# Reading plain weight quarters from the weights in later passes, on a seven-product block matmul chain

**Trace summary.** The page is one execution under the profiler, slowest core; times in us unless marked ns, Lnnn a source line. Parts: engine busy times, 40 slices in busy tenths (PEclk is TensorE's granted clock), DMA queues, the critical chain, the costliest instruction groups (busy, mean ns, idle before and its releaser), DMA issues.

```text
span 4840.6 us, 83917 instructions; the slowest of 8 cores (4822.8 to 4840.6 us)
## 1 busy us (share of the span) xinstructions
PE 4759.0 (98%) x29264; PEld 2668.7 (55%) x29264; DVE 2491.2 (51%) x3381; ACT 1453.4 (30%) x2547; POOL 616.0 (13%) x1170
## 2 busy tenths in 40 slices
PE   8999999999999999999999999999999999999999
PEld 4455556555555555555555555555555555555555
DVE  5774433556744336577343365773433657734334
ACT  5431122154311222543112225431222254312211
POOL 1021121111111111111111111111111111111110
PEclk9999999999999999999999999999999999999999
DMA  8998889966575558565755585657555856575556
GB/s 154 199 138 162 136 130 140 167 169 178 105 159 108 110 105 166 158 178 104 159 108 107 105 167 159 178 105 160 107 105 105 174 155 174 106 161 105 105 105 140
DMA packets 212805, 672.44 MB, mean 139 GB/s; under 512 B 23856, under 2 KB 52656, under 8 KB 212400
## 3 DMA queue, kind: packets, MB, share of 16 engines
q0 software_dynamic: 166144, 566.31, 60.5%
q1 hardware_dynamic: 46112, 100.68, 7.4%
q10 hardware_dynamic: 144, 0.09, 0.0%
HBM read 1065.44 MB, written 62.91 MB: 233 GB/s over the span
## 4 chain that ended last, share of the span: by engine, by line
PE 92%; DMA 4%; DVE 1%; issue 1%; ACT 0%; SPq 0%; DVEq 0%; POOL 0%; ACTq 0%; POOLq 0%
PE PS L646 70%; PE PS L597 18%; PE PS L517 2%; DMA raw<-wts 2%; PE PS L739 2%; DMA wc<-zL 1%; DMA part<-t 0%; DMA wc<-wsum 0%; DMA zB<-x 0%; PE PS L499 0%; PE PS L699 0%; DVE wsum L929 0%; PE PS L719 0%; DMA t<-xf 0%; DMA part<-smb 0%
## 5 line engine op out<-in xcount | busy, mean ns | idle before, releaser
L379 POOL DMA_DIRECT2D raw<-wts x817 | 435.2, 535 | 3616.4 <-PE PS L646 2967.4
L964 DVE TENSOR_TENSOR Vb<-PS,Vb 128x416 f32<-128x416 f32 (+1 forms) x180 | 105.3, 585 | 1034.8 <-ACT Vb L1393 1021.7
L929 DVE TENSOR_TENSOR wsum<-raw 128x2048 bf16<-128x2048 bf16 x360 | 426.9, 1219 | 61.1 <-DMA raw<-wts 57.7
L597 PE MATMUL PS<-zG,raw 128*128 128x416 bf16 (+1 forms) x2336 | 445.1, 338 | 1.5 <-DVE wsum L858 0.7
L597 PE MATMUL PS<-zJ,raw 128*128 128x416 bf16 (+1 forms) x2112 | 415.1, 337 | 4.4 <-ACT wsum L1315 4.1
L1393 ACT ACTIVATE Vb<-PS 128x416 f32<-128x416 f32 (+1 forms) x180 | 92.3, 513 | 909.1 <-PE PS L646 897.7
L597 PEld LDWEIGHTS PS<-zG,raw 128*128 128x128 bf16 x2336 | 227.7, 98 | 184.4 <-issue 5.8
L646 PE MATMUL PS<-zB,wsum 128*128 128x416 bf16 (+1 forms) x1600 | 293.4, 336 | 8.0 <-ACT Vb L1393 8.0
L646 PE MATMUL PS<-zG,raw 128*128 128x416 bf16 (+1 forms) x1600 | 296.5, 338 | 4.5 <-DMA raw<-wts 4.5
L597 PEld LDWEIGHTS PS<-zJ,raw 128*128 128x128 bf16 x2112 | 205.7, 98 | 168.1 <-issue 9.5
L646 PE MATMUL PS<-zC,wsum 128*128 128x416 bf16 (+1 forms) x1600 | 293.6, 336 | 4.6 <-DVE Ub L971 4.4
(11 more groups left out here) (213 smaller groups left out, 6916.7 us busy)
## 6 DMA issues: line engine op xcount, KB each, us to landing
raw<-wts POOLq DMA_DIRECT2D x817, 512.0 KB, 9.0
raw<-wc POOLq DMA_DIRECT2D x224, 512.0 KB, 4.5
wc<-wts POOLq DMA_DIRECT2D x96, 128.0 KB, 13.8
zK<-x SPq DMA_DIRECT2D x24, 512.0 KB, 9.0
zK<-wts POOLq DMA_DIRECT2D x15, 512.0 KB, 20.3
smb<-xf SPq DMA_DIRECT2D x16, 416.0 KB, 4.9
t<-xf SPq DMA_DIRECT2D x16, 416.0 KB, 6.8
part<-smb SPq DMA_DIRECT2D x16, 416.0 KB, 6.8
```

Source lines behind the costliest of these rows:

```text
L379: g.dma_start(out=raw[:, n % NRAW, :], in_=source(u)).then_inc(wl[n % NRAW], 16)
L597: mm = pe.matmul(out=PS[:, bank, 0:Th], lhsT=wt[:, k * P:(k + 1) * P], rhs=rhs, start=(m in OPENS and k == 0), stop=(k == 3), skip_group_c ...
L929: v.tensor_tensor(out=wsum[:, WS_SLOT[name], :], in0=a, in1=b, op=op).then_inc(d_ws, 1)
L964: v.tensor_tensor(out=Vb[:, 0:Th], in0=PS[:, 3, 0:Th], in1=Vb[:, 0:Th], op=ALU.add).then_inc(d_22, 1)
```

**Timings so far.**

| what | before |
|---|---|
| time, median of 3 runs | 5125.26 us (4844.53 to 5529.88) |
| the profiled execution's own time, and its span | 4842.19 us, 4840.6 us |
| TensorE matmul busy | 4759.0 us, 98% of the span |
| VectorE, ScalarE, GpSimd busy | 51%, 30%, 13% |
| chain that ended last | 92% TensorE, 4% DMA, 1% VectorE |
| mean granted TensorE clock of the eight cores | 0.997 to 0.999 |
| issue to landing, median: f32 weight loads; bf16 loads of the stored tensor | 9.0 us; 4.5 us |
| 96 copies from weights to the stored tensor | 128 KB each, 13.8 us |

**Task.**

```python
xn = layernorm(x)                                   # 1024 features
q, k, v = split(xn @ Wqkv.T + bqkv)                 # 16 heads of 64
o = softmax(mask + scale * q @ k.T) @ v             # 64 prompt positions at a time on this kernel's layout
attn = o @ Wproj.T + bproj
h = silu(xn @ w1.T * w1_s) * (xn @ w2.T * w2_s)     # w1, w2: 4096 x 1024
h = gelu(h @ h1.T * h1_s)                           # h1, h2: 4096 x 4096
h = gelu(h @ h2.T * h2_s)
out = x + attn + h @ w3.T * w3_s                    # w3: 1024 x 4096
```

**Modification.** The stored tensor now holds only the sums (32 units of 512 KB, written as whole rows of one unit). The 96 copies are gone. In later passes a load reads plain quarters of several weight units out of the f32 weights; a ring of the same six slots holds them beside the units of sums. The sums are laid out anew in SBUF, two quarters M6/M7 and two M5/M3 together, and VectorE makes the second block's sums of a step in another order between its other work. In the first pair of each layer the product M2 is cut after 10 or 15 of its 16 parts, and M6 is done before the rest of it. Attention's projection has a third tile for its residual. The first weight loads wait for other x tiles than before. For a group of 64 tokens the two halves of the values are done side by side, in one bank. Some ScalarE work at the end of the steps and of a layer changes places, and the order of some VectorE sums at the layers' ends does too.

```diff
+def _later_units():
+    out = [("c", "M1", 3)]
+    for s in range(4, 20, 2):
+        out += [("c", "M2", s), ("c", "SA", s), ("c", "SB", s), ("c", "M2", s + 1), ("c", "SA", s + 1),
+                ("c", "M4", s), ("c", "SB", s + 1)]
+    return out
...
-            + [("b", i) for i in range(32)] * (t == 0) + [("c", i) for i in range(56)] * (t > 0)
+            + [("b", i) for i in range(32)] * (t == 0) + _later_units() * (t > 0)
...
     if g == 0:
-        return [(0, "M1"), (0, "M7"), (0, "M2"), (0, "M6"), (1, "M1"), (0, "M5"), (0, "M3"), (0, "M4")]
+        return [(0, "M1"), (0, "M7"), (0, "M6"), (0, "M2"), (0, "M5"), (1, "M1"), (0, "M3"), (0, "M4")]
...
-    rest = (smb[:, 0:TM], t1b[:, :].bitcast(F32))
+    rest = (smb[:, 0:TM], t1b[:, :].bitcast(F32), antb[:, :].bitcast(F32))
...
                 elif kind == "c":
-                    s, w, m = BLOCKS[4 * i + 3]
-                    g.wait_ge(p_s, s_at(t, s, w, m))
+                    s = u[2]
+                    last = {"M1": (s + 1, "M1"), "SA": (s, "M7"), "SB": (s, "M3"), "M4": (s + 1, "M4"),
+                            "M2": (s + 1, "M1") if s < 19 else (s, "M2")}[i]
+                    g.wait_ge(p_s, s_at(t, last[0], 1, last[1]))
...
-            def quarter(i):
...
-                g.dma_start(out=wc_d[n // 4, :, 512 * (n % 4):512 * (n % 4 + 1)],
-                            in_=wts[U_B + u, :, 512 * q:512 * (q + 1)]).then_inc(wq, 16)
+            def later(u, slot):
+                _, kind, s = u
+                j = 2 * (s - 4)
+                done = wl[slot]
+                def plain(at, lo, hi, q):
+                    g.dma_start(out=raw[:, slot, at:at + 512 * (hi - lo)].rearrange("p (u c) -> p u c", c=512),
+                                in_=wts[U_B + lo:U_B + hi, :, 512 * q:512 * (q + 1)].rearrange("u p c -> p u c")
+                                ).then_inc(done, 16)
+                if kind == "M1":
+                    plain(0, j + 2, j + 4, 0)
+                elif kind == "M2":
+                    plain(0, j, j + 2, 1)
+                    if s < 19:
+                        plain(1024, j + 2, j + 4, 0)
+                elif kind == "M4":
+                    plain(0, j, j + 4, 3)
+                else:
+                    g.dma_start(out=raw[:, slot, :], in_=ws_d[j + (kind == "SB"), :, :]).then_inc(done, 16)
...
-                if 2 <= n < 8:
-                    g.wait_ge(x0[n - 2], 16)
+                if n in (2, 3):
+                    g.wait_ge(x0[n + 2], 16)
...
-                if t == 0 and u[0] == "L" and u[3] == "A22":
...
-                        for i in range(q, q + 3):
-                            quarter(i)
...
+                if gs == 64:
...
+                    for k in range(CH):
+                        for c in range(2):
+                            mm = pe.matmul(out=PS[64 * c:64 * c + 64, 4 + n % 3, 0:512],
+                                           lhsT=zw[J_][:, k, off:off + gs],
+                                           rhs=raw[:, slot_of(t, ("v", 2 * c + k // 4)),
+                                                   (k % 4) * 512:(k % 4 + 1) * 512],
+                                           start=(k == 0), stop=(k == CH - 1), tile_position=(0, 64 * c),
+                                           skip_group_check=True)
...
-            def first_three(t, L):
...
+            def first_four(t, L):
+                part = 10 if L else 15
+                done, before = (a_g, lambda o, j: g_at(t, L - 1, j, o)) if L else (d_h0, lambda o, j: h_at(t, j, o))
+                w1 = weights(t, L, 0, "M1")
+                bank_free(t, L, 0, "M1")
+                pe.wait_ge(done, before("21", 14))
+                chain(t, L, 0, "M1", w1, 0, 15)
+                w2 = weights(t, L, 0, "M2")
+                bank_free(t, L, 0, "M2")
+                chain(t, L, 0, "M2", w2, 0, part)
+                pe.wait_ge(done, before("11", 15))
+                chain(t, L, 0, "M1", w1, 15, 16).then_inc(p_m, 1)
+                product(t, L, 0, "M7")
+                product(t, L, 0, "M6")
+                pe.wait_ge(done, before("21", 15))
+                chain(t, L, 0, "M2", w2, part, 16).then_inc(p_m, 1)
```

More of the change, by code:

```diff
@@ L27, with _values @@
 GBASE = [sum(len(g) for g in GROUPS[:t]) for t in range(NT)]
-VBASE = [2 * b for b in GBASE]
+def _values(t):
+    n, last = len(GROUPS[t]), GROUPS[t][-1][1] == 64
+    return [(0, g) for g in range(n)] + [(1, g) for g in range(n - last)]
+V_SEQ = [_values(t) for t in range(NT)]
+VBASE = [sum(len(V_SEQ[i]) for i in range(t)) for t in range(NT + 1)]
 NRAW = 6
@@ L49, in _layer_units, with _dmas @@
     return out
+def _later_units():
[4 more added lines that the diff above has]
+    return out
+def _dmas(u):
+    return 2 if u[:2] == ("c", "M2") and u[2] < 19 else 1
 def _units(t):
     return ([("v", i) for i in range(4)] + [("qk", i) for i in range(8)]
-            + [("b", i) for i in range(32)] * (t == 0) + [("c", i) for i in range(56)] * (t > 0)
+            + [("b", i) for i in range(32)] * (t == 0) + _later_units() * (t > 0)
             + _layer_units(0) + _layer_units(1) + _layer_units(2))
@@ L59 @@
 UNIT_AT = {x: i for i, x in enumerate(UNITS)}
+FILLS = [sum(_dmas(UNITS[j][1]) for j in range(i % NRAW, i + 1, NRAW)) for i in range(len(UNITS))]
 WEIGHT = {"M1": "A11", "M2": "A12", "M3": "S4", "M4": "A22", "M5": "S1", "M6": "S2", "M7": "S3"}
@@ L162, in build_nc @@
     smb = sb("smb", [P, 1024], F32)
-    ant = sb("ant", [P, 1024], BF16)
+    antb = sb("ant", [P, 4 * HM], BF16)
+    ant = antb[:, 0:1024]
     raw = sb("raw", [P, NRAW, 2048], BF16)
@@ L231, in build_nc @@
         a_si, d_h0 = sem("a_si"), sem("d_h0")
-        d_wc, wq = sem("d_wc"), sem("wq")
+        d_wc = sem("d_wc")
         sw = [sem("sw%d" % i) for i in range(4)]
@@ L252, in loaded @@
             n = UNIT_AT[t, u]
-            return wl[n % NRAW], 16 * (n // NRAW + 1)
+            return wl[n % NRAW], 16 * FILLS[n]
         def pair(t, L, g):
@@ L283, in ngr, with sum_room, block_sum @@
             return len(GROUPS[t])
[L285 to L301, removed]
+        def sum_room(s, m):
+            return 2 * ((s + 1) % 2) + (m in ("M5", "M3"))
+        def block_sum(s, w, m):
+            o = 512 * (w + 2 * (m in ("M7", "M3")))
+            r = sum_room(s, m)
+            if r == 0:
+                return smb[:, :].bitcast(BF16)[:, o:o + 512]
+            if r == 1:
+                return zl[:, o:o + 512]
+            if r == 2:
+                return wsf[:, 6144 + o:6656 + o]
+            return zl[:, 2048 + o:2560 + o] if o < 1024 else ant[:, o - 1024:o - 512]
         def u_buf(s, w):
@@ L309, in x_buf @@
         def x_buf(w):
-            return fb[:, 6 + w, :]
+            return fb[:, 6, :] if w else Xb[:, :]
         @block.gpsimd
@@ L372, in _ @@
                     slot_free(*UNITS[n - NRAW])
-                if 2 <= n < 8:
-                    g.wait_ge(x0[n - 2], 16)
-                if t == 1 and u == ("c", 0):
+                if n in (2, 3):
+                    g.wait_ge(x0[n + 2], 16)
+                if t == 1 and u == ("c", "M1", 3):
                     for i in range(4):
-                        g.wait_ge(sw[i], 64 * 8)
-                    g.wait_ge(wq, 16 * 96)
-                g.dma_start(out=raw[:, n % NRAW, :], in_=source(u)).then_inc(wl[n % NRAW], 16)
-                if t == 0 and u[0] == "L" and u[3] == "A22":
-                    q = PBASE[u[1]] + u[2]
-                    if not 7 <= q <= 10:
-                        q = 3 * (q if q < 7 else q - 4)
-                        for i in range(q, q + 3):
-                            quarter(i)
+                        g.wait_ge(sw[i], (32 if i == 3 else 16) * 8)
+                if u[0] == "c":
+                    later(u, n % NRAW)
+                else:
+                    g.dma_start(out=raw[:, n % NRAW, :], in_=source(u)).then_inc(wl[n % NRAW], 16)
                 if u[0] == "pj":
@@ L412, in load_res @@
                     s.wait_ge(d_tr, GBASE[t] + ngr(t))
-                else:
-                    s.wait_ge(ps[oc - 2], 16 * (t + 1))
-                s.dma_start(out=rest[oc % 2][:, 0:TOKS[t]], in_=feat(xf_in, t, oc)).then_inc(rl[oc], 16)
+                elif oc == 2:
+                    s.wait_ge(p_av, GBASE[t] + ngr(t))
+                else:
+                    s.wait_ge(ps[oc - 3], 16 * (t + 1))
+                s.dma_start(out=rest[oc % 3][:, 0:TOKS[t]], in_=feat(xf_in, t, oc)).then_inc(rl[oc], 16)
             def store_part(t, oc):
                 s.wait_ge(d_pj, 16 * t + 2 * (oc + 1))
-                s.dma_start(out=feat(part_d, t, oc), in_=rest[oc % 2][:, 0:TOKS[t]]).then_inc(ps[oc], 16)
+                s.dma_start(out=feat(part_d, t, oc), in_=rest[oc % 3][:, 0:TOKS[t]]).then_inc(ps[oc], 16)
             def load_part(t, oc):
@@ L430, in store_out, with store_sums @@
                                 in_=zf[I_ if oc < 4 else H_][:, g, 0:TOKS[t]]).then_inc(ou[oc], 16)
[L432 to L438, removed]
```

(137 more changed lines are left out.)

32 lines of the change are left out of this document (10 added, 22 removed).

**Outcome.** New time over old: 1.0132, so slower.

The changed kernel is slower: 4908.2 to 4915.2 us in three runs against 4844.5 and 4851.0 us of the kernel before, a ratio of 1.0132 with a 95% interval of 1.0102 to 1.0161. In some runs of every kernel here the cores of one die or of both show a lower clock and take longer (5563.4 us at 0.854 in one run of the changed kernel), and all comparisons leave these runs out. The profiled execution took 4911.19 us, its span is 4909.6 us, against 4842.19 and 4840.6 us.

The account below looks back on a forecast made before the run. The prediction took TensorE to bound the kernel, with gains in the first pass, the start and TensorE's own work: 8 + 6 + 3 + 7 = 24 us, from 4842 to 4818 us, range 4795 to 4848 us.

Parts of the forecast that it names:

- TensorE is the bound in the later passes: Later passes, w1/w2 steps and h1: TensorE busy 60.00 of 60 us and all 260.00 us, so feeding it earlier gains nothing.
- The new loads keep the DMA at three quarters of its time: w1 and w2 steps of later passes: DMA stays near three quarters of its time, so late units get little weight.
- The strongest way to slower: Later w1/w2 steps: a late sum or M4 unit holds TensorE 0.8 us in 64 steps, adding 51 us; little weight.
- The orders at the layers' ends: At a layer's end, ScalarE order and split M2 remove about 6 us of TensorE's 8.1 us wait on the U copy.
- Fewer stores and another order of sums in the first pass: First pass, w1 and w2 steps: TensorE idles 15.8 of 160 us; these changes give back some 8 us.
- The start: First loads behind other x tiles shorten TensorE's 19.0 us wait for normalized x; 3 us counted, as later value weights come later.
- The packed values: Values, last group: 16 products cost as 8 by running two together, saving 1.8 us in each of four passes, 7 us.

**Why the prediction was wrong.**

The main cause of the slowdown: in the w1 and w2 steps of the later passes the load of the plain quarters for product M4, 512 KB for two steps, can be issued only when the slot of the M4 load before it is let go. That is 8.4 us before its use, and issue and load together take about 10.5 us. It put 32 waits, 66.5 us, on TensorE, and the clock losses behind them. With that one load made for a single step at a time, and so issued earlier and half as large, the kernel took 4827.2 us (one run) instead of 4911; with the new reading alone put into the old kernel it took 4929 to 4940 us.

The forecast was 24 us faster, 4818 us, in a range up to 4848; it came out 1.3% slower. Step by step:

- *TensorE is the bound in the later passes, so nothing is to be won there.* The reading of the rows was right, and it was used in one direction only. An engine that is busy 60.00 of 60 us has no slack, so each late load is paid in full.
- *The new loads keep the DMA at three quarters of its time, so a late unit (one load into a slot of the ring) is unlikely.* This is the step that failed. The share did come out near it (0.80), but throughput was not the question. The question was when a load may start. With a longer hold of a slot, in a ring of six with loads issued in order, the release of an old slot sets the issue of the next load, and the distance of 8.4 us to its use lay in the diff and in the rows: 12 products of 0.70 us, against a median of 9.0 us to land a 512 KB load from the f32 weights. With M4's load made for single steps the share was 0.93 and such waits 2.1 us. The earlier issue and the smaller load were not tried apart. The strongest way to slower was named with the right unit and too small: 0.8 us in each of 64 steps, 51 us, where 32 waits of 2.1 us by mean, 66.5 us, were measured, and without the clock.
- *The clock.* It was not in the sum. In the second pass the 20 steps got 24.2 us longer. 17.3 us of waits came and one of 1.0 us went; the remaining 7.8 us were matmuls at a lower granted clock, 0.94 over 60 us of the steps. Over the span the two large groups of step matmuls with loaded weights were busy for 792.1 us against 769.5 us before, 22.6 us more for the same work.
- *The orders at the layers' ends bring some 6 us.* The 8.1 us wait of TensorE on the copy of a result by ScalarE did go, but it was not at a layer's end. At 480 us, in the middle of h1's pairs, VectorE had waited 9.8 us for the load of the projection's residual tile, and the copy that frees TensorE's bank stood behind VectorE's work. It was 8.1 us on the slowest core, 1.7 to 5.5 us on six others and absent on one. With the new reading alone and two residual tiles it came on four cores, with up to 8.1 us; in the changed kernel, with three tiles, it is absent on all. That the third tile did it fits this but was not isolated. At the real end, that of the steps, the change made a new wait: the last h1 quarter comes late from the ring, VectorE's sum S1 waits 4.4 us for it, and behind S1 stand the additions that free TensorE's bank. That cost 18.2 us of waits in five passes; with S1 moved behind the additions they were gone and the kernel took 4879.6 and 4883.4 us.
- *Fewer stores and another order of sums in the first pass bring 8 us.* On the slowest core they bring nothing: its h1 begins at 252.7 us against 251.8 before, since TensorE waited 19.1 us on additions of VectorE, four of the five waits over 2 us. The slowest core misleads here, as the other seven have 4.8 to 16.0 us of these waits. By mean of the eight cores the steps of the first pass took 200.5 us (192.6 to 209.4) against 206.6 (204.4 to 210.0), 6.1 us less, so the term was near its size. But the reason given for it is not borne out: with the new reading alone, which keeps the old order of sums and as many stores, the steps took 200.6 us as well. What made them shorter is open, so the near size is in part luck. VectorE had waited 20.1 us, on the slowest core, for the stores of the sums to leave the buffers that it writes next.
- *Nothing was forecast for the rest of the first pass.* Between the start of h1 and the values of the second pass the changed kernel is 27 us shorter on the slowest core and 16.7 us by mean of the eight; with the new reading alone it is 14.7 us. The DMA share in the middle of the pass fell from 0.92 to 0.70, the 96 copies being gone, and on the slowest core the 8.1 us wait, a 4.5 us wait for a weight load and 2.4 us on a U sum disappeared.
- *The start brings 3 us.* TensorE's wait for normalized x is 14.7 us instead of 19.0 on the slowest cores, but over the eight cores it is 14.2 to 19.8 us before and 14.7 to 19.9 us after, and the first step product starts at 45.0 and 44.9 us by mean: nothing was won.
- *The packed values bring 7 us.* Right: 7.8 us in the four passes by mean of the eight cores (98.3 to 90.5). The last group's 16 products went in 1.92 us. In the Trainium skill, "TensorEngine Tiling (Array Packing)", section "Theoretical Speedup", a factor of up to 2 stands for a side of at most 64; the trace gives 0.22 to 0.12 us a product, 1.8.

The account of the 69.0 us between the two slowest cores: the steps of the four later passes took 882.5 us against 793.3, 89.2 more. Their hidden layers took 14.6 us more (2991.1 against 2976.5): each start of h1 lost some 5.6 us (4.0 us of wait and 1.6 us at the low clock in the second pass), and about 10 us of short waits on ScalarE's copies of V went away; that leaves some 2 us unassigned. Against this stand 28.4 us won up to the second pass's steps and 6.5 us for the values of the three passes after that. By mean of the eight cores the loss is 62.9 us, from 4832.0 to 4894.9 us.

**What to carry to other kernels.**

For a ring of buffers filled in order, write down for each load which earlier use must end before it can be issued, and hold the time from there to its own first use against the time from issue to landing. The DMA share said nothing of it here (0.80 with 66.5 us of waits, 0.93 with 2.1). A unit that is held longer than its neighbours delays the load that takes its slot next and all loads behind that one. Where an engine is busy without a gap, count each late load as wait plus the slower matmuls behind it, and look at what stands behind a waiting instruction in the queues of the engines that free its banks. Before a small gain or loss is read off the slowest core, look at the same stretch on the other cores.

**What the runs showed of the hardware that was not expected.**

Short waits in an otherwise full stretch took the granted clock down: it was 0.94 over 60 us with three waits of 0.9 to 2.3 us. It did not fall behind all of them, and the length of the wait did not decide alone. On the slowest core the next eight matmuls were slower than their usual 1.57 us behind 12 of the 32 waits, of 2.0 to 4.0 us; behind six others of 2.1 to 2.7 us they were not. So they took 2.93 us behind a wait of 2.34 us and 1.57 us behind one of 2.61 us. In the second pass this added 45% to the waits' own cost (7.8 on 17.3 us).

The DMA engines kept TensorE fed at a share of 0.93 and 192 GB/s, with a 512 KB load of stored sums landing in 8.0 us by median, where a load of the stored tensor took 4.9 us in the kernel before at a share of 0.57.
